# Quantised self-attention with two batches per step: stationary queries, streaming head-masked keys, block-masked V

### What is the reference?

```python
def _fq(x, delta, zp, n_bits):
    xi = _round_ste(x / delta) + zp
    xq = jnp.clip(xi, 0.0, 2.0 ** n_bits - 1.0)
    return (xq - zp) * delta

def _attn(x, ctx, wq, wk, wv, wo, bo, dq, dk, dv, dw):
    b, n, _ = x.shape
    m = ctx.shape[1]
    q = (x @ wq).reshape(b, n, H, DH).transpose(0, 2, 1, 3)
    k = (ctx @ wk).reshape(b, m, H, DH).transpose(0, 2, 1, 3)
    v = (ctx @ wv).reshape(b, m, H, DH).transpose(0, 2, 1, 3)
    sim = jnp.einsum('bhid,bhjd->bhij', _fq(q, dq, 128.0, 8), _fq(k, dk, 128.0, 8)) * SCALE
    attn = jax.nn.softmax(sim, axis=-1)
    out = jnp.einsum('bhij,bhjd->bhid', _fq(attn, dw, 0.0, 8), _fq(v, dv, 128.0, 8))
    out = out.transpose(0, 2, 1, 3).reshape(b, n, D)
    return out @ wo + bo
...
h1 = _ln(x, ln1_g, ln1_b)
x = _attn(h1, h1, a1_wq, a1_wk, a1_wv, a1_wo, a1_bo, d_q1, d_k1, d_v1, d_w1) + x
```

### What was edited?

Each step now takes two batches, 16 steps in all. The queries are copied by ScalarE into a 128-column tile and stay stationary; GpSimd spreads the keys instead of the queries, with two operations of 896 columns per step, and these stream through TensorE. So the scores lie with 2 x 64 query rows on partitions (56 of each 64 used) and 896 columns of head and key. V is computed on 112 partitions, with the keys twice, and laid out under a constant block mask, by two operations per step with both operands in SBUF. Products of the transposed weights with this V, for two sets of heads, accumulate in PSUM, and the result is the output; VectorE's mask and gather are gone, and ScalarE copies the output.

```diff
@@ -700,223 +700,186 @@
 def quantised_self_attention(nc, m):
...
-        hs = pair("hs", [128, NQ])
-        vs = pair("vs", [NQ, D], dt)
-        vr = sb("vr", [NQ, D])
-        vc = sb("vc", [NQ, D], BF16)
-        qb = pair("qb", [128, HQ], dt)
...
-        pn = sb("pn", [128, NT, NQ])
-        pr = pair("pr", [128, NT, NQ], dt)
-        pt = pair("pt", [NQ, HQ], dt)
-        masked = sb("masked", [128, 4, NQ])
...
+        ql = pair("ql", [128, 128], BF16)
+        hs = pair("hs", [128, 2, KK])
+        kb = pair("kb", [128, 2, HQ], BF16)
+        vr = sb("vr", [KK, 2 * D])
+        vc = sb("vc", [KK, 2 * D], BF16)
+        vs = pair("vs", [KK, 2, 2, D], BF16)
+        e = pair("e", [128, HQ])
+        total, inv = sb("total", [128, H]), sb("inv", [128, H])
+        pn = sb("pn", [128, HQ])
+        pr = pair("pr", [128, HQ], BF16)
+        pt = pair("pt", [KK, HALF, 128], BF16)
+        sp_ = ps("sp", [128, 4, BANK])
+        tp = ps("tp", [128, 2 * BANK], BF16)
...
             def _(pool):
+                for p in range(2):
+                    pool.memset(ql[p][:, :], 0.0).then_inc(set_once, 1)
+
                 def step(n, p, live):
                     if live(2):
                         pool.wait_ge(s_done, n - 1)
-
-                    pool.tensor_tensor(qb[p][:, :].rearrange("p (h q) -> p h q", h=H),
-                                       (m.qi if quantised else m.q)[:, tokens(n)].rearrange("p (o q) -> p o q", o=1)
-                                       .to_broadcast([128, H, NQ]),
-                                       m.mask_head[:, :].rearrange("p (h o) -> p h o", o=1)
-                                       .to_broadcast([128, H, NQ]), ALU.mult).then_inc(q_spread, 1)
-                sweep(pool, step, 0)
+                    for b in range(2):
+                        last = pool.tensor_tensor(
+                            heads(kb[p][:, b, :]),
+                            m.ki[:, bass.ds((2 * n + b) * NQ, NQ)].rearrange("p (o q) -> p o q", o=1)
+                            .to_broadcast([128, H, NQ]), spread(m.mask_head), ALU.mult)
+                    last.then_inc(k_spread, 1)
+                sweep(pool, step, 0, total=PAIRS)
 
             @block.tensor
             def _(pe):
                 def step(n, p, live):
                     if live(0):
-                        pe.wait_ge(q_spread, n + 1)
+                        pe.wait_ge(q_copied, n + 1)
+                        pe.wait_ge(k_spread, n + 1)
                         if live(2):
-                            pe.wait_ge(exped if quantised else s_shifted, n - 1)
-                        for t in range(NT):
-                            last = pe.matmul(sp_[:, p, NQ * t:NQ * t + NQ], qb[p][:, 128 * t:128 * t + 128],
-                                             (m.ki if quantised else m.k)[:, tokens(n)], start=True, stop=True)
+                            pe.wait_ge(exped, n - 1)
+                        for a in range(2):
+                            for b in range(2):
+                                last = pe.matmul(sp_[64 * b:64 * b + 64, 2 * p + a, 0:HALF * NQ],
+                                                 ql[p][:, 64 * b:64 * b + 64],
+                                                 kb[p][:, b, HALF * NQ * a:HALF * NQ * (a + 1)],
+                                                 start=True, stop=True, tile_position=(0, 64 * b))
                         last.then_inc(s_done, 1)
+                        pe.wait_ge(h_doubled, n + 1)
+                        if live(1):
+                            pe.wait_ge(v_rounded, n)
+                        for b in range(2):
+                            last = pe.matmul(vp[0:KK, D * b:D * b + D], hs[p][:, b, :], m.a1wv[:, :],
+                                             start=True, stop=True)
+                        last.then_inc(v_done, 1)
                     if live(1):
                         if live(2):
                             pe.wait_ge(p_copied, n - 1)
                         wait_apart(pe, p_ready, n, beat)
-                        for t in range(NT):
-                            out = (tp[0:NQ, 0, 128 * t:128 * t + 128] if quantised else
-                                   tp[0:NQ, t // 4, 128 * (t % 4):128 * (t % 4) + 128])
-                            last = pe.transpose(out, pr[1 - p][:, t, :], ident[:, :])
+                        for j in range(HALF):
+                            last = pe.transpose(tp[0:KK, 128 * j:128 * j + 128],
+                                                pr[1 - p][:, KK * j:KK * j + KK], m.ident_bf[:, :])
                         last.then_inc(p_turned, 1)
                     if live(2):
                         pe.wait_ge(v_ready, n - 1)
                         if live(3):
-                            pe.wait_ge(o_masked, n - 2)
+                            pe.wait_ge(o_out, n - 2)
                         wait_apart(pe, p_copied, n - 1, beat)
-                        for g in range(4):
-                            last = pe.matmul(op[32 * g:32 * g + 32, p, 0:4 * NQ], vs[p][:, 32 * g:32 * g + 32],
-                                             pt[p][:, 4 * NQ * g:4 * NQ * (g + 1)], start=True, stop=True,
-                                             tile_position=(0, 32 * g))
+                        for b in range(2):
+                            for a in range(2):
+                                for g in range(4):
+                                    last = pe.matmul(op[32 * g:32 * g + 32, NQ * b:NQ * b + NQ],
+                                                     vs[p][:, b, a, 32 * g:32 * g + 32],
+                                                     pt[p][:, 2 * g + a, 64 * b:64 * b + NQ],
+                                                     start=a == 0, stop=a == 1, tile_position=(0, 32 * g),
+                                                     skip_group_check=True)
                         last.then_inc(o_done, 1)
-                    if live(0):
-                        pe.wait_ge(h_copied, n + 1)
-                        if live(1):
-                            pe.wait_ge(v_rounded if quantised else v_ready, n)
-                        pe.matmul(vp[0:NQ, 0:D], hs[p][:, :], wv, start=True, stop=True).then_inc(v_done, 1)
-                sweep(pe, step, 2)
+                sweep(pe, step, 2, total=PAIRS)
 
             @block.scalar
             def _(act):
+                act.wait_ge(set_once, 2)
+
                 def step(n, p, live):
                     if live(0):
                         if live(2):
+                            act.wait_ge(s_done, n - 1)
+                        act.activation(ql[p][:, :].rearrange("p (b q) -> p b q", b=2)[:, :, 0:NQ],
+                                       m.qi[:, pair_tokens(n)].rearrange("p (b q) -> p b q", b=2), ACT.Copy
+                                       ).then_inc(q_copied, 1)
+                        if live(2):
                             act.wait_ge(v_done, n - 1)
-                        act.activation(hs[p][:, :], m.h[:, tokens(n)], ACT.Copy).then_inc(h_copied, 1)
-                        if quantised:
...
-                            if live(2):
-                                act.wait_ge(weighed, n - 1)
-                            act.activation(e[p][:, :, :].rearrange("p t q -> p (t q)"), sp_[:, p, 0:NT * NQ], ACT.Exp,
-                                           scale=m.alpha[:, 0:1]).then_inc(exped, 1)
...
+                        act.activation(hs[p][:, :, :].rearrange("p b (o q) -> p b o q", o=2),
+                                       m.h[:, pair_tokens(n)].rearrange("p (b o q) -> p b o q", b=2, o=1)
+                                       .to_broadcast([128, 2, 2, NQ]), ACT.Copy).then_inc(h_doubled, 1)
+                    if live(3):
+                        act.wait_ge(o_done, n - 2)
+                        act.activation(m.att[:, pair_tokens(n - 3)], op[:, 0:KK], ACT.Copy).then_inc(o_out, 1)
                     if live(0):
+                        act.wait_ge(s_done, n + 1)
+                        if live(2):
+                            act.wait_ge(weighed, n - 1)
+                        act.activation(e[p][:, :].rearrange("p (a k) -> p a k", a=2),
+                                       sp_[:, 2 * p:2 * p + 2, 0:HALF * NQ], ACT.Exp,
+                                       scale=m.alpha[:, 0:1]).then_inc(exped, 1)
                         act.wait_ge(v_done, n + 1)
...
+                        if live(1):
+                            act.wait_ge(v_clipped, n)
+                        act.activation(vr[:, :], vp[0:KK, 0:2 * D], ACT.Identity, bias=m.round[0:KK, 0:1],
+                                       scale=m.rdelta[0:KK, 2:3]).then_inc(v_rounded, 1)
+                sweep(act, step, 3, total=PAIRS)
 
             @block.vector
             def _(dve):
+                def step(n, p, live):
+                    if live(0):
+                        dve.wait_ge(exped, n + 1)
```

(174 more changed lines are left out.)

### What did one profiled run look like?

How to read it: one execution, slowest core, us unless ns; L and a number is a source line. 1 busy time by engine, 2 the same in 40 slices (tenths; PEclk the granted TensorE clock), 3 DMA queues, 4 the chain that set the end, 5 groups by cost and what they waited for, 6 DMA issues and landing times. The chain is left out here.

```text
span 2311.7 us, 58368 instructions
## 1 busy us (share of the span) xinstructions
PE 1911.3 (83%) x20005; PEld 1291.4 (56%) x20005; DVE 1630.2 (71%) x2948; ACT 1309.5 (57%) x2351; POOL 1001.5 (43%) x1181
## 2 busy tenths in 40 slices
PE   4888666699999999999887777445699999999988
PEld 3887233266666666666533444223366666666653
DVE  4899597666666666666433224998499999999984
ACT  2555243366666676666533333222588888888863
POOL 2333162355455455445000000331488888888840
PEclk9999798799999999999888888555799999999999
DMA  7777000233333233333009991000111111111100
GB/s 195 247 242 234 9 1 0 64 84 94 86 86 98 82 88 98 85 94 88 21 11 282 266 256 37 0 0 0 54 42 40 40 40 40 46 47 40 40 1 16
DMA packets 64287, 190.37 MB, mean 82 GB/s; under 512 B 19886, under 2 KB 27295, under 8 KB 64223
## 3 DMA queue, kind: packets, MB, share of 16 engines
q1 hardware_dynamic: 59614, 164.95, 26.0%
q0 software_dynamic: 4608, 24.58, 2.7%
HBM read 127.13 MB, written 25.49 MB: 66 GB/s over the span
## 5 line engine op out<-in xcount | busy, mean ns | idle before, releaser
L1284 DVE TENSOR_REDUCE c_part<-c_mxp 128x1 f32<-128x500 f32 x672 | 428.8, 678 | 211.9 <-PE c_mxp L1164 211.7
L1232 ACT ACTIVATE c_e<-c_stp 125x896 f32<-125x896 f32 x384 | 349.3, 917 | 167.7 <-PE c_stp L1178 166.4
L1927 ACT ACTIVATE c_e<-c_sp,alpha 128x750 f32<-128x750 f32 x448 | 391.8, 886 | 78.3 <-PE c_sp L1872 78.0
L1164 PE MATMUL c_mxp<-c_kh,c_qb 128*128 128x500 f16 x672 | 254.5, 381 | 7.2 <-DVE c_part L1284 3.7
L1963 DVE TENSOR_SCALAR c_ph<-c_e,c_inv 128x1500 f16<-128x1500 f32 x224 | 259.8, 1160 | 0.1
L1949 DVE TENSOR_SCALAR c_pt<-c_tp 125x768 bf16<-125x768 f16 x448 | 243.2, 546 | 1.0 <-PE c_tp L1885 0.2
L1885 PE MATMUL c_tp<-ident_h,c_ph 128*128 128x128 f16 x2688 | 223.8, 219 | 21.9 <-DVE c_pt L1949 21.5
L1885 PEld LDWEIGHTS c_tp<-ident_h,c_ph 128*128 128x128 f16 x2688 | 177.2, 98 | 106.2 <-DVE c_pt L1949 57.7
L1872 PE MATMUL c_sp<-c_ki,c_qb 128*128 128x375 bf16 x896 | 218.7, 326 | 12.2 <-ACT c_e L1927 11.8
L1178 PE MATMUL c_stp<-c_qs,c_ks 103*128 103x224 f16 x1536 | 210.2, 259 | 2.5 <-ACT c_e L1232 2.5
L742 POOL TENSOR_TENSOR s_qb<-qi,mask_head_ 128x896 bf16<-128x896 f32 (+1 forms) x32 | 54.7, 1712 | 324.8 <-SPq L735 231.9
(11 more groups left out here) (276 smaller groups left out, 3723.3 us busy)
## 6 DMA issues: line engine op xcount, KB each, us to landing
c_ct<-ctx_turned SPq DMA_DIRECT2D x64, 750.0 KB
ctx_turned<-l_ct POOLq DMA_DIRECT2D x32, 750.0 KB, 4.1
c_ks<-c_kh SPq DMA_DIRECT2D x256, 93.8 KB
f_ct<-ctx_turned SPq DMA_DIRECT2D x32, 750.0 KB
l_cn<-in_ctx SPq DMA_DIRECT2D x32, 672.0 KB
f_cn<-in_ctx SPq DMA_DIRECT2D x32, 672.0 KB
c_ks<-c_kl SPq DMA_DIRECT2D x128, 93.8 KB
l_cn<-in_ctx SPq DMA_DIRECT2D x32, 78.0 KB
```

The lines of the kernel that those rows point to most:

```text
L1164: pe.matmul(mxp[:, (PIECES * p + s) % 2, 0:500], qh[p][:, 128 * (s // 3):128 * (s // 3) + 128], kh[p][:, 500 * (s % 3):500 * (s % 3) + 500 ...
L1232: act.activation(e[:, j % (2 * GROUP), :].rearrange("p (a c) -> p a c", a=2), stp[0:KP, 2 * (j % 2):2 * (j % 2) + 2, 0:448], ACT.Exp, scal ...
L1284: dve.reduce_max(part[:, s // 3, s % 3:s % 3 + 1], mxp[:, (PIECES * p + s) % 2, 0:500], axis=AX.X).then_inc(piece_max, 1)
L1927: act.activation(e[t % E_BUFFERS][:, HALF * h:HALF * h + HALF] .rearrange("p (k c) -> p k c", k=2), sp_[:, 2 * h:2 * h + 2, 0:375], ACT.Ex ...
```

### What were the times without the change?

| | us |
| --- | --- |
| time, median of 3 (range) | 2308.91 (2307.79 to 2310.90) |
| the profiled execution: own time / span | 2313.39 / 2311.70 |
| busy in the whole span: PE / DVE / ACT / POOL | 1911.3 / 1630.2 / 1309.5 / 1001.5 |
| first and last start of the query spread on GpSimd | 1443.07 / 1588.90 |
| end of the stage's last operation (VectorE, gather) | 1606.40 |
| 1445 to 1590 (145 us): PE / DVE / ACT / POOL busy | 64.37 / 133.93 / 32.64 / 52.16 |
| granted TensorE clock in 1445 to 1590 | 0.50 of full speed |

### Did it help?

Faster: a run takes 2.4% less time than it did.

The changed kernel takes 2254.32 us (2249.61 to 2256.90), the one before beside it 2309.23 us: a ratio of 0.976 with a 95% interval of 0.9746 to 0.9773, 54.9 us faster. That lies inside the range; the likeliest case, 2270 us, was 16 us too slow. Timed once more, the ratio was 0.9798 (0.9771 to 0.9826), or 45.2 us.

The account below looks back on a forecast made before the run. VectorE's time per step bounds the stage: 5.1 us undisturbed plus about 2.1 us waiting makes 7.2 us per pair, 115 us for 16 pairs plus 9 us, against 163 us before: 39 us less, 2270 us, range 2238 to 2293.

Parts of the forecast that it names:

- the likeliest case: Whole kernel: predicted 2270 us, with the changed stage 39 us shorter than its 163 us before.
- VectorE as the bound: Changed stage: VectorE's time per step counts, as it is busy for 133.93 of 145 us before the change.
- Waiting for GpSimd: VectorE's step: between one and two of GpSimd's 1.69 us operations per pair waited out, about 2.1 us.
- the three operations that were to meet GpSimd: Second half of VectorE's step: V layout, weighting and rounding read SBUF while GpSimd's two operations of 1.69 us run.
- The undisturbed pair: VectorE's step for two batches without meeting GpSimd: estimated 5.1 us, against 5.7 us for two undisturbed batches.
- fill and drain: Start and end of the changed stage: about 9 us on top of 115 us for 16 pairs.
- The forecast's low case: VectorE gets between GpSimd's operations without waiting: a pair takes 5.3 us, the kernel about 2240 us.

### Why was the prediction right, and what of it was mis-sized?

**The main cause.** The stage became 46.2 us shorter (164.2 to 118.0 us), and VectorE's time per step is why: 10.1 us for two batches before, 6.90 us for a pair after. Runs that took parts away divide it. With GpSimd's spread left out for all but the first two steps, leaving out VectorE's mask and gather shortened the stage by 18.2 us (125.2 to 107.0), and going from there to the changed kernel's two batches per step by another 19.7 us (107.0 to 87.3). The rest, 8.3 us, is what VectorE loses less by meeting GpSimd: 39.0 us before (164.2 against 125.2), 30.7 us after (118.0 against 87.3). With the spread in every step, the same two moves shortened the stage by 17.4 us (to 146.8) and by 28.8 us (to 118.0).

**VectorE as the bound, right.** The prediction took VectorE's time per step for the time of the stage. With the spread taken away for all but two steps, both stages fell to VectorE's undisturbed step, 3.7 us per batch before and about 4.8 us per pair after. TensorE, at a granted clock of 0.50 and 0.55 of full speed in these two runs (1445 to 1515; 0.50 is the lower of its two levels, 1.2 GHz), set neither: in the pair's step VectorE waits no more than 0.2 to 0.3 us for its transposes.

**Waiting for GpSimd, right in mechanism, and in size partly by luck.** The prediction said that between one and two of GpSimd's two 1.69 us operations per pair would be waited out, about 2.1 us. The trace shows steps that alternate: one waits 1.36 us (the rounding, 1.99 against 0.63 us), the next 2.90 us (the V layout 1.54 us and the rounding 1.36 us), 2.13 us in the mean. Taking the spread away gave 30.7 us for 16 pairs, 1.9 us each. But between one and two operations is anything from 1.7 to 3.4 us, and no row stood behind the choice of 2.1. Of the three operations that were to meet GpSimd, the V layout and the rounding did; the weighting, the one that had waited before, takes 1.08 us throughout, as it gets in ahead of GpSimd. The Trainium skill's "SBUF — State Buffer" states in its section on the two separate sides that VectorE, in an operation with two SBUF inputs or in a two-port mode, and GpSimd hold a shared port pair exclusively, for a whole instruction, and that whichever starts first gets it. The trace agrees: with GpSimd ahead by 0.15 us the weighting of before took 1.97 us; with a V layout of VectorE already running in the changed kernel, GpSimd's two operations took 4.67 us instead of 3.38.

**The undisturbed pair, mis-sized.** This is the term that was off: 5.1 us per pair, built as twice an undisturbed batch without mask and gather (2 x 2.84 us), less 0.6 us for operations twice as wide. Measured, the pair takes 4.7 to 4.9 us. Two larger errors stand behind it, in opposite directions, so it is luck that the term came within 0.3 us.

- Mask and gather were priced at their durations, 0.9 us per batch. Left out, they gave 0.6 us (18.2 us over 32 steps). They had stood between the scaling of the sums, the reciprocal and the weighting, each of which needs the one before: in these traces an operation that needs the result of the one before it starts 0.04 us after that one's end, and one that does not starts 0.08 us before it.
- Two batches per step were priced too low. The one row behind the 0.6 us, the weighting of 1.09 us at 896 columns against 2 x 0.56 us, gives 0.03 us of it. Without mask, gather and spread, a batch took 3.14 us in a step of its own and a pair 4.78 us: 1.5 us per pair are saved, and not 0.6. (The stage gains 19.7 us and not 24, as filling and draining the pipeline takes longer with pairs: 16.4 us before the first and after the last weighting, against 10.0.) Of VectorE's operations, the mean durations in these two runs show where the 1.5 us come from: the copy of the turned weights takes 690 ns for a pair and 617 ns for one batch, since the second batch fills other partitions (112 instead of 56) and hardly adds columns; scaling, reciprocal and clip of V save 0.1 to 0.2 us each (226 against 2 x 213, 245 against 2 x 201, 285 against 2 x 211 ns). The large ones save little: 1085 against 2 x 567 ns for the weighting. The new V layout costs 0.45 us more than the old clamps (2 x 409 against 2 x 186 ns). These sum to about 0.8 us per pair. The other 0.7 us should be waits between operations, for VectorE's own results and for TensorE's transposes, which come once per pair instead of once per batch; that is worked out as what is left, and was not tried by itself.

From two widths of the weighting in these runs, 567 ns for 392 columns and 1085 ns for 896, follows about 1.03 ns per column and 0.16 us fixed. The Trainium skill's "VectorE: DVE Perf Modes" gives, in its section on the TRN2 errata, (N + 151) / 0.96 ns for a float32 sum of two tensors. Taken for this product, that makes an estimate of 566 and 1091 ns, with which the trace's 567 and 1085 ns agree.

With 6.9 instead of 7.2 us per pair, and with 7.6 instead of 9 us left to fill and drain, the stage comes to the measured 118 us and not 124. It gave 46.2 us where 39 were forecast: 7 of the 16 us by which the likeliest case was too slow. The other 9 us (54.9 less 46.2) are no part of the changed stage. L2's full attention, with the same code in both kernels, took 187.3 us in the first trace of before and 172.8 us in a second one of the same program, against 173.3 to 176.8 us in six others. In the first pair of traces, this stage and the changed one together make 57.6 of the 58.9 us between the spans. The whole kernels vary too, 2300.4 to 2313.4 us for before and 2249.6 to 2261.6 us for after, and the two comparisons gave 54.9 and 45.2 us; that L2's stage is behind this in the executions that were not traced is likely and not shown. What makes that stage vary stays open.

The forecast's low case counted 5.3 us for a pair that does not wait, where its own sum had 5.1; with 5.1 it would have been about 2236 us and not 2240, just under the range.

### What carries over to other kernels?

An operation's duration is not what its removal saves: look at what stands behind it, and whether that still waits for an earlier result (0.9 us of mask and gather per batch gave 0.6). Put more work on idle partitions before putting more columns into an instruction: the copy of twice the weights on twice the partitions took 690 instead of 617 ns, the weighting with over twice the columns 1085 instead of 567. And where GpSimd works on SBUF beside a busy VectorE, price much of its time as VectorE's: of the 54 us that its 32 spreads take alone (1.69 us each), VectorE lost 39.0 us before and still loses 30.7 of the 118 us after.

### What did the runs show of the hardware?

Not every operation of VectorE waits for GpSimd. At the start of the changed stage GpSimd runs eight spreads without a pause. The timeline of after there, GpSimd and VectorE:

```profile
1429.83 13.43 POOL L752 TENSOR_TENSOR s_kb<-ki_,mask_head_ 128x896 bf16<-128x896 bf16 x8
```

```profile
1435.34 1.09 DVE L843 TENSOR_REDUCE s_total<-s_e 128x16 f32<-128x896 f32 x1 [6.65 <-ACT s_e L828]
1436.46 1.66 DVE L852 TENSOR_SCALAR s_total<-s_total,delta 128x16 f32<-128x16 f32 x1
1438.04 1.85 DVE L857 TENSOR_SCALAR s_vc<-s_vr 112x256 bf16<-112x256 f32 x1
1439.81 0.24 DVE L862 RECIPROCAL s_inv<-s_total 128x16 f32<-128x16 f32 x1
1439.97 3.56 DVE L867 SCALAR_TENSOR_TENSOR s_vs<-s_vc,mask_pair_ 112x256 bf16<-112x256 bf16 x2
```

The scaling of 16 sums takes 1.66 us (0.23 us when GpSimd is idle) and the clip of V 1.85 us (0.29 us): operations of one tensor and a scalar wait too. The sum of 896 columns (1.09 us) and the reciprocal (0.24 us) run as ever in the midst of it. And two spreads in a row let VectorE in between them: no operation of VectorE's in this stage loses more than 1.6 us, less than one spread of 1.69 us. GpSimd can wait for more than one operation. The second spread of the pair that began at 1510.58 in the timeline of after:

```profile
1512.38 2.87 POOL L752 TENSOR_TENSOR s_kb<-ki_,mask_head_ 128x896 bf16<-128x896 f32 x1
```

It took 2.87 instead of 1.69 us, behind the rest of the V layout (to 1512.70) and the whole weighting (1512.62 to 1513.70): the weighting, though it came later, went ahead of the spread that was waiting.
